# Moving the input transposes of the next-but-one batch from the end of a step into its eighth feed-forward tile

**Trace summary.** One profiled execution on the slowest core, in us unless ns is written; L12 is line 12 of the kernel. 1 busy time (PEld: TensorE's weight loads), 2 busy tenths in 40 slices (PEclk: granted clock), 3 DMA queues, 4 the chain that ended last, 5 costly groups with the idle time before them and its releaser, 6 DMA issues.

```text
span 726.0 us, 17268 instructions; the slowest of 8 cores (723.0 to 726.0 us)
## 1 busy us (share of the span) xinstructions
PE 616.4 (85%) x5874; PEld 446.5 (62%) x5874; DVE 448.4 (62%) x968; ACT 315.1 (43%) x469; POOL 182.0 (25%) x188
## 2 busy tenths in 40 slices
PE   5779874597679998999799979997999888976987
PEld 5558642344344775577657765776578647864776
DVE  3853777556757785677667767776777555441431
ACT  0233234463457335643564356435733572325332
POOL 4027004302340332032303230323032203320332
PEclk9955697787759999899999999999999899999899
DMA  8950021104112201230113111300230011000100
GB/s 230 320 145 1 6 71 53 34 19 94 36 51 56 75 28 42 46 85 29 42 35 87 35 44 40 91 28 25 49 82 28 25 26 32 28 19 2 24 20 19
DMA packets 36900, 40.00 MB, mean 55 GB/s; under 512 B 10840, under 2 KB 31872, under 8 KB 36304
## 3 DMA queue, kind: packets, MB, share of 16 engines
q1 hardware_dynamic: 34416, 29.24, 15.8%
q10 hardware_dynamic: 2400, 9.67, 4.2%
HBM read 16.50 MB, written 2.62 MB: 26 GB/s over the span
## 4 chain that ended last, share of the span: by engine, by line
PE 67%; DVE 13%; issue 7%; ACT 4%; DMA 4%; SPq 2%; POOL 1%; ACTq 1%; DVEq 0%; POOLq 0%
PE ps L1091 37%; PE ps L1312 7%; PE ps L1221 5%; PE ps L1067 3%; DVE m_q L1842 3%; PE ps L1142 3%; DMA o_raw<-in_q 3%; PE ps L1233 2%; PE ps L1084 2%; PE ps L1182 2%; ACT probs L836 2%; PE ps L1193 2%; PE ps L1163 1%; DVE ff_g L1893 1%; SPq L396 1%
## 5 line engine op out<-in xcount | busy, mean ns | idle before, releaser
L1091 PE MATMUL ps<-ah,w 128*128 128x256 f16 x960 | 156.0, 276 | 4.2 <-DVE ah L1767 2.3
L1842 DVE TENSOR_REDUCE m_q<-ps 128x4 f32<-128x1024 f32 x80 | 95.7, 1218 | 36.8 <-PE ps L1142 36.5
L602 POOL TENSOR_TENSOR ff_l<-ff_g,ff_h 128x256 fp32r<-128x256 f32 x80 | 58.5, 732 | 227.4 <-ACT ff_h L872 227.1
L1091 PEld LDWEIGHTS ps<-ah,w 128*128 128x128 f16 x960 | 94.9, 99 | 26.1 <-issue 13.2
L836 ACT ACTIVATE probs<-ps,sc 128x1024 f32<-128x1024 f32 x80 | 86.7, 1110 | 48.3 <-PE ps L1182 47.6
L1091 PE MATMUL ps<-al,w 128*128 128x256 f16 x320 | 88.4, 276 | 0.0
L862 ACT ACTIVATE ff_g<-ps,cvec,sc 128x256 f32<-128x256 f32 x80 | 45.0, 563 | 95.1 <-PE ps L1091 88.9
L1893 DVE SCALAR_TENSOR_TENSOR ff_g<-ps,cvec,ff_g 128x256 f32<-128x256 f32 x80 | 38.5, 481 | 69.3 <-ACT ff_g L862 65.9
L872 ACT ACTIVATE ff_h<-ff_g 128x256 fp32r<-128x256 f32 x80 | 33.3, 416 | 84.8 <-DVE ff_g L1893 81.7
L1312 PE MATMUL ps<-w_h,ff_h 128*128 128x320 f32 x160 | 55.7, 348 | 9.8 <-POOL ff_l L602 9.8
L845 ACT ACTIVATE probs<-ps,sc 77x1024 f32<-77x1024 f32 x40 | 44.4, 1110 | 21.5 <-PE ps L1193 21.3
(11 more groups left out here) (185 smaller groups left out, 1270.2 us busy)
## 6 DMA issues: line engine op xcount, KB each, us to landing
w<-in_w ACTq DMA_DIRECT2D x3, 1152.0 KB, 25.2
o_c<-o_raw SPq DMA_DIRECT2D x16, 192.0 KB, 3.6
x_in<-in_x SPq DMA_DIRECT2D x8, 320.0 KB, 3.4
xb<-in_x SPq DMA_DIRECT2D x8, 320.0 KB, 3.0
out<-late SPq DMA_DIRECT2D x8, 320.0 KB, 2.2
q<-qk_h SPq DMA_DIRECT2D x16, 128.0 KB, 2.6
o_c<-o_raw SPq DMA_DIRECT2D x16, 128.0 KB, 3.6
q<-q_h SPq DMA_DIRECT2D x16, 128.0 KB, 2.1
```

What stands on the lines that cost most here:

```text
L602: nc.gpsimd.tensor_tensor(ff_l[:, m % 2], ff_g[:, m % 2], ff_h[:, m % 2].bitcast(f32), ALU.subtract).then_inc(ffl_done.sem, 1)
L1091: last = mm(dst, lhs, rhs, start=(n == 0), stop=(n == len(pairs) - 1))
L1842: V.tensor_reduce(m_q[0][:, :, n, :], flat[s].rearrange("p (g k) -> p g k", k=N), AX.X, ALU.max, negate=True).then_inc(max_red.sem, 1)
```

**Timings so far.**

| | before |
|---|---|
| median of 3 runs | 728.41 us |
| the profiled execution, its own time | 727.55 us |
| its span, slowest core (core 1) | 726.0 us |
| span of the other cores | 723.0 to 725.3 us |
| TensorE busy | 616.4 us (85%) |
| VectorE busy | 448.4 us (62%) |
| ScalarE busy | 315.1 us (43%) |
| GpSimd busy | 182.0 us (25%) |
| mean granted TensorE clock | 0.905 |
| one reduce of a pair's self maxima (L1842, 80 of them), mean | 1.218 us |
| one addition of a bias on GpSimd (L580), mean | 1.53 to 1.55 us |

**Computes.**

```python
# x (64, 256, 320), context (64, 77, 192); 20 heads of 16; FF_IN = 1280
h1 = _ln(x, n1_g, n1_b)
x = _attn(h1, h1, q1, k1, v1, o1_w, o1_b, heads) + x          # self-attention
h2 = _ln(x, n2_g, n2_b)
x = _attn(h2, context, q2, k2, v2, o2_w, o2_b, heads) + x     # cross-attention
h3 = _ln(x, n3_g, n3_b)
proj = h3 @ ff_w1 + ff_b1
a, g = jnp.split(proj, 2, axis=-1)
return a * jax.nn.gelu(g, approximate=False) @ ff_w2 + ff_b2 + x
```

**Change tried.** The transposes of batch i+2 become a unit of the score ring, after the maxima of the eighth feed-forward tile (m = 7), in steps 2 to 5; ScalarE's high part follows there, VectorE's low part comes before tile 8, and the normalisation that feeds them comes after tile 5 instead of tile 6. Steps -1, 0 and 1 keep the transposes at their end. The context's transposes move from pair 3 to pair 1 (from step 3 on). The cross maxima start at pair 2 instead of 1. The first self maximum moves from beside the output projections to behind the values, and the later ones move up by a place or so. The third normalisation and its transposes come earlier in the attention part. GpSimd's additions of the first two biases go from tiles 5 and 6 to the start of the next step.

```diff
--- before.py
+++ after.py
@@ -202,15 +202,18 @@
 
 
 
-        MAX2_AT = {1: (0, 1), 2: (2,), 3: (3,), 4: (4,), 5: (5,), 6: (6, 7)}
+        MAX2_AT = {2: (0, 1), 3: (2, 3), 4: (4,), 5: (5,), 6: (6, 7)}
         MT2_AT, RECIPROCAL_AT = 7, 4
 
         QK_SELF, QK_CROSS = {7: 0, 8: 1}, {1: 2, 2: 3, 3: 4}
-        CTX_AT = 3
-
-        MAX_AT = {"oproj": (0,), 3: (1,), 4: (2,), "q2": (3,), 5: (4, 5), 6: (6, 7), 7: (8, 9)}
-
-        MT_AT, TR2_AT, TR3_AT = 8, 8, 3
+
+        def ctx_at(i):
+
+            return 1 if i > 2 else 3
+
+        MAX_AT = {"v": (0,), "oproj": (1,), 3: (2,), 4: (3,), "q2": (4,), 5: (5, 6), 6: (7, 8), 7: (9,)}
+
+        MT_AT, TR2_AT, TR3_AT, TR1_AT = 8, 8, 2, 7
         QK_FIRST = {3: 0, 4: 1, 5: 2, 6: 3, 7: 4}
 
 
@@ -266,6 +269,7 @@
                     units += [(("tr", 2), FFN, tr_lo[2], 1)]
             units += [(("kv2", 0), SELF, v2_copied, 1)]
             units += [(("rb", 0), SELF, o_norm[0], 1), (("v", 0), QKV, v_copied, KT)]
+            units += max_units("v")
             units += [(("rb", 1), CROSS, o_norm[1], 1), (("oproj", 0), SELF, resid[0], 1),
                       (("oproj", 1), CROSS, resid[1], 1)]
             units += max_units("oproj") + max_units(3)
@@ -274,6 +278,8 @@
             units += max_units("q2")
             for m in range(5, NM + 1):
                 units += max_units(m)
+                if m == TR1_AT:
+                    units += [(("tr", 0), NORM1, tr_lo[0], 1)]
                 if m == TR2_AT:
                     if QKV not in on:
                         units += [(("late", 2), CROSS, tr_lo[2], 1)]
@@ -641,14 +647,12 @@
                 rstd(1, 1)
                 after_norm(1, 1)
                 cut_w1(5)
-                add_bias(0, 2)
                 cut_w1(6)
                 cut_w1(7)
                 cut_w1(8)
                 rstd(0, 3)
                 after_norm(0, 3)
                 cut_w1(9)
-                add_bias(1, 1)
 
             def step(i):
 
@@ -662,6 +666,8 @@
                     add_bias(2, i - 2)
                 if FFN in on and SELF in on:
                     rstd(2, i - 2)
+                    add_bias(0, i)
+                    add_bias(1, i - 1)
                 tile(0)
                 if SELF in on:
                     out_lo(0, i)
@@ -678,17 +684,13 @@
                 if NORM1 in on:
                     rstd(0, i + 2)
                 tile(5)
-                if SELF in on:
-                    add_bias(1, i)
-                tile(6)
-                if QKV in on:
-                    add_bias(0, i + 1)
-                for m in range(7, NM):
+                for m in range(6, NM):
                     tile(m)
 
             def tail_step(i):
 
                 add_bias(2, i - 2)
+                add_bias(1, i - 1)
                 for m in range(TAIL_REC):
                     ff_lo(m, i - 2)
                 out_lo(1, i - 1)
@@ -970,13 +972,13 @@
                         tr_hi_part(1, i, flat[tab["tr", 1][0]])
                     if m == 4 and SELF in on:
                         q2_hi_part(i, tab["q2", 0][0])
+                    if m == TR1_AT and NORM1 in on:
+                        tr_hi_part(0, i + 2, flat[tab["tr", 0][0]])
                     if m == TR2_AT and QKV not in on and CROSS in on:
                         tr_hi_part(2, i - 1, flat[tab["late", 2][0]])
                 if QKV in on:
                     load_table(ACT.Exp, exp_table, i + 1)
                     exps1(0, i + 1, tab["st", 0][0])
-                if NORM1 in on:
-                    tr_hi_part(0, i + 2, ps_t0)
 
             def tail_step(i):
 
@@ -1326,7 +1328,7 @@
                         max_turn(1, i - 1, ps_f2[1])
                     if T in qk_at(on)[0] and QKV in on:
                         qk(qk_at(on)[0][T], i + 1, on)
-                    if SELF in on and T == CTX_AT:
+                    if SELF in on and T == ctx_at(i):
                         ctx_turn(i, take_pv(0, 1, i, on, bank_of))
                     if SELF in on and T % 2 and T > 1:
                         values1(T // 2 - 1, i, take_pv(0, T // 2 - 1, i, on, bank_of))
@@ -1466,6 +1468,7 @@
                 tile(1)
                 if QKV in on:
                     values(i + 1, take(tab, ("v", 0), i))
+                pairs_maxima("v")
                 if CROSS in on:
                     spread_rec(1, i - 1, take(tab, ("rb", 1), i))
                 if SELF in on:
@@ -1486,6 +1489,8 @@
                 for m in range(5, NM):
                     tile(m)
                     pairs_maxima(m)
+                    if m == TR1_AT and NORM1 in on:
+                        transposes(0, i + 2, flat[take(tab, ("tr", 0), i)])
                     if m == TR2_AT and QKV not in on and CROSS in on:
                         transposes(2, i - 1, flat[take(tab, ("late", 2), i)])
                 if FFN in on:
@@ -1494,8 +1499,6 @@
                     scores1(0, i + 1, take(tab, ("st", 0), i))
                 if FFN in on:
                     ff2(NM - 1, i - 2, on)
-                if NORM1 in on:
-                    normalised_input(i)
 
             def tail_step(i):
 
@@ -1916,29 +1919,29 @@
                     if CROSS in on:
                         for u in MAX2_AT.get(T, ()):
                             reduce2(u, i - 1, ps_f2)
-                    if QKV in on and CROSS in on and T == 1:
+                    if QKV in on and CROSS in on and T == 1 and i <= 2:
                         tr_lo_part(0, i + 1, ps_t0)
                     if T in qk_at(on)[0] and QKV in on:
                         qk_parts(qk_at(on)[0][T], i + 1)
-                    if SELF in on and T == CTX_AT:
+                    if SELF in on and T == ctx_at(i):
                         ct_parts(i, pv_bank(0, 1))
                     if SELF in on and T % 2 and T > 1:
                         out_copy(0, T // 2 - 1, i, pv_bank(0, T // 2 - 1))
+                    if SELF in on and FFN in on and T == 6:
+                        layer_norm(2, i - 2)
                 if SELF in on and FFN in on:
-                    layer_norm(2, i - 2)
+                    normalise(2, i - 2, i)
                 if SELF in on:
                     out_copy(0, NG - 1, i, pv_bank(0, NG - 1))
                 if SELF in on and CROSS not in on:
                     return
                 for g in range(NG):
+                    if g == TR3_AT + 1 and FFN in on and SELF in on:
+                        tr_lo_part(2, i - 2, flat[tab["tr", 2][0]])
                     if g in qk_at(on)[1] and QKV in on:
                         qk_parts(qk_at(on)[1][g], i + 1)
-                    if g == TR3_AT + 1 and FFN in on and SELF in on:
-                        tr_lo_part(2, i - 2, flat[tab["tr", 2][0]])
                     if g >= 1 and CROSS in on:
                         out_copy(1, g - 1, i - 1, pv_bank(1, g - 1))
-                    if g == 1 and FFN in on and SELF in on:
-                        normalise(2, i - 2, i)
                     if g == RECIPROCAL_AT and SELF in on:
                         reciprocal(0, i)
                 if CROSS in on:
@@ -2090,9 +2094,11 @@
                 if NORM1 in on:
                     layer_norm(0, i + 2)
                 for m in range(5, NM):
+                    if m == TR1_AT + 1 and NORM1 in on:
+                        tr_lo_part(0, i + 2, flat[tab["tr", 0][0]])
                     tile(m)
                     pairs_maxima(m)
-                    if m == 6 and NORM1 in on:
+                    if m == 5 and NORM1 in on:
                         normalise(0, i + 2, i)
                     if m == 6 and QKV not in on and CROSS in on:
                         normalise(2, i - 1, i, "late")
```

**Effect.** The edit saved 0.55% of the run time.

| | before | after |
|---|---|---|
| median, first comparison | 728.05 us | 725.32 us |
| median, second comparison on one other chip | 729.13 us | 725.94 us |
| lowest to highest of the second comparison | 724.8 to 731.7 us | 723.6 to 727.6 us |
| the profiled execution, its own time | 727.55 us | 726.60 us |
| its span, slowest core | 726.0 us (core 1) | 725.0 us (core 2) |

The ratio of the times is 0.9945 (95% interval 0.9923 to 0.9966) in the first comparison and 0.9958 (0.9936 to 0.9980) in the second: the change makes the kernel faster by about half a per cent, 3 to 4 us. In three of the eleven runs after in the first comparison the cores of one die were slower at a lower mean clock (735 to 743 us), and such runs count in the medians but in no ratio here: the other eight lie between 719.5 and 726.6 us, their median at 724.3 us.

A forecast was written before the change was run, and what follows sets the result against it. The prediction took TensorE to bound the steady steps. Terms 1.5 + 0.7 - 0.7 - 0.4 = 1.1 us a step over about five steps gave 5.5 us, so 728.4 to 722.9 us, range 717.0 to 728.2.

The forecast's parts named there:

- TensorE bounds the steps and only its idle time can pay: Steady steps: TensorE busy 62.3 of 68 us at full clock, so gain only from idle time, under 6 us a step.
- The waits at the seam between steps shrink by 1.5 us: Seam between two steps: of three TensorE waits, 2.0 us together, most should go, about 1.5 us a step.
- The prediction's own rival: VectorE makes TensorE wait 1.5 us more a step, seam keeps 1.1 us: 731 us; slower by over 0.2%, chance 0.11.
- kv2's wait shrinks by 0.7 us: Attention part: kv2's 1.0 us wait behind the third transposes' low part shrinks by 0.7 us, that unit coming a pair earlier.
- 0.7 us lost where a maximum enters behind the values: Beside the values: one maximum more delays the second reciprocal spread and first output projection, costing 0.7 us a step.
- 0.4 us lost at the last Gelus: Eighth tile: the high part delays ScalarE's last Gelus by up to 0.8 us, costing 0.4 us at ff_l.
- GpSimd's biases leave tiles that had slack: Feed-forward tiles: GpSimd's biases, 1.5 us each, leave tiles that had slack; no term in the sum.

**Why the prediction came out as it did.**

The prediction said 722.9 us, 5.5 us less than before, from 1.1 us a step over five steps. Measured are 725.3 us, 2.7 us less, and 3.2 us less in a second comparison. A step here goes from one output operation of VectorE to the next, the seam is its first 8 us, and a fall is a stretch in which the granted clock of TensorE is 0.50 (1.2 GHz) instead of 1.00 (2.4 GHz). The main cause of the gain is that a step at the full clock has become 0.5 to 0.8 us shorter (the second 71.8 to 71.1 us), and 1.1 us behind the fourth output, and that one wait accounts for as much as the whole of it: kv2, the projection of the context, takes the PSUM slot that the third transposes had; it waited 1.0 us until their low part was read, and no longer does. Putting only the third normalisation and its transposes back lengthens the step to 72.9 us and the time to 740.1 us. Moving them alone takes the wait out of the kernel before and makes its steps 0.6 to 1.1 us shorter, falls of equal length compared; at 130 us of lower clock, on a straight line of span against time at the lower clock over the cores, it stands at 720.6 us, where the kernel before stands at 723.5 and the whole change at 720.6. The other parts gave and took about as much as each other.

Point by point:

- "TensorE bounds the steps and only its idle time can pay": right. TensorE is busy 66.1 us of a 71.8 us step before and 66.2 us of 71.1 after. (The prediction took a step for 68 us; the stretch that it read is 4 us shorter than one.)
- "The waits at the seam between steps shrink by 1.5 us": this step failed. The seam's waits went from 2.6 to 2.2 us. The context's wait of 0.8 us went, but the cross maxima's waits for the output and their reduces grew from 1.2 to 1.4 us and that for the exponentials from 0.4 to 0.5. They hang on VectorE's order and on ScalarE, which the move does not shorten: the output operation (0.88 us) and the reduces still come one after the other. The prediction's own rival, a seam that keeps 1.1 of the 1.5 us, was right on this, though it put it down to the exponentials alone. With the input's and the context's transposes put back and all else as changed, a step with a short fall takes 72.6 us against 72.2 (the second) and 72.4 against 72.5 to 72.9 (the third), and behind the fourth output TensorE is idle 0.4 us more. So what the title names is worth from a few tenths of a microsecond lost to 0.4 us gained in a step. Done alone it is a loss (739.7 us): the cross maxima then wait 1.2 us for the output, in a gap that the transposes had filled, and the moved transposes 1.1 us for a reduce.
- "kv2's wait shrinks by 0.7 us": right in mechanism, 1.0 us in size, all of it.
- "0.7 us lost where a maximum enters behind the values": 0.6 us, all of it at the reciprocal's spread; the output projection, which the prediction counted too, has no wait of its own. With the maxima at their old places that wait is gone, but the moved transposes then wait 1.1 us instead of 0.4, and the step is 0.4 us longer (71.5 us).
- "0.4 us lost at the last Gelus": not seen; the wait for ff_l is 0.9 us before and after. Instead the moved transposes wait 0.4 us for a reduce, the wait ahead of the maxima's own transposes (0.6 us) went, and the maxima's is 0.2 us longer.
- "GpSimd's biases leave tiles that had slack": the rows of GpSimd's releases to TensorE don't change, so nothing contradicts it; it wasn't tried.

The sum by measured terms is 0.4 + 1.0 - 0.6 + 0 = 0.8 us a step, against 0.5 to 0.8 us by the length of the first three steps and 1.1 predicted. The direction and the range were right, and the mis-sized term is the seam's: 0.4 us instead of 1.5. Errors the other way, 0.3 us too little for kv2 and 0.4 us for Gelus that cost nothing, made the sum come nearer than its terms.

What the prediction left out is the clock. A fall behind a seam costs 1.1 to 1.6 us when short and 2.6 us when long, more than the change gains in most steps. The whole change left the number of falls about where it was (14 of 32 seams before, 16 and 14 after), so the gain shows. That was luck, as the prediction had no reason for it: the third normalisation alone saves the same wait, has a fall behind all of 32 seams, and measures 727.2 us, which can't be told from the kernel before (ratio 0.9960 to 1.0015). The change with the maxima at their old places has four full-clock steps of the same sum (283.1 against 283.0 us) and a fall behind one seam, and measures 720.7 us. Leaving the transposes where they were gives nearly equal steps, 30 falls and 733.7 us. In this sense the part named in the title matters, by 8 us, of which about 1 us remains at an equal clock. The falls are counted in one execution of each kernel; the mean time at the lower clock over all executions in the ratios goes the same way (125 us before, 124 and 127 after, 139, 116 and 147 us in these three).

Why a seam is followed by a fall in one kernel and not in another is open. The falls counted come behind the seam's idle (TensorE busy 0.7 of 2 us ahead of one), but two falls in the kernel before begin 26 us behind an output, and the kernel before and the one with only the third normalisation moved have the same seam with the same waits, yet 14 and 32 falls. The Trainium skill, in "TensorE: Matmul & The Clock Gate", section "What's actually happening", says that the gate's check of activity runs free of the kernel, so that the point of the transition varies. The traces agree in that cores with the same instructions have falls in different steps of one execution (713.7 to 725.0 us). A step's length may then decide, beside its idle time, which seams are hit; this is a guess, and no run here isolates it, since none changed the length without moving work.

**What to carry to other kernels.**

Compare steps at an equal granted clock, core by core, before you credit or blame a change of half a per cent: the median of the slowest core mixes idle time saved with falls of the clock. A wait counted as removable should be followed to what ends it: here the waits in one chain (output, reduces, exponentials) grew behind the one of 0.8 us that was taken away, while the wait of 1.0 us for a late producer went entirely when the producer moved. A part of a change that is good among the others can be a loss alone, so each part is to be judged in place.

**What the runs showed of the hardware.**

The clock falls although no wait of TensorE in the steps shown of before and after is over 1.0 us: waits of 0.2 to 0.8 us that lie together at the seam come ahead of a fall. A fall of 6.8 us lengthened a step by 2.6 us, and across cores 1 us more at the lower level goes with 0.22 to 0.36 us of span. Both are less than the half that a TensorE without idle time would lose (an estimate from the two levels); that waits take up the rest is likely and was not tried.

All eight cores of the changed kernel ran the same whole step at the full clock (granted 1.00 over 71.5 us, behind the first output); in such a step of 71.1 us TensorE is busy 66.2 us. The Trainium skill, in "TensorE: Matmul & The Clock Gate", section "Seeing it yourself", says to budget 1.95 GHz for sustained dense matmuls on all cores. The granted clock of the eight profiled executions is 1.00 or 0.50 and nothing between, so for these executions the measurement decides.
